# Row maxima split into bf16 high and low parts before they are turned and added to the scores

## The edit

VectorE writes the maxima in f32 as before (into a compact tile), then copies them to bf16 (the high parts) and subtracts that copy from the f32 values into bf16 (the low parts). Both parts lie beside each other in one 128-column tile, so that one turn moves both. The turn is a bf16 product with a bf16 identity, the turned parts are copied to a bf16 tile, and `pick_row` is bf16 with ones in two rows for each head, so that one product adds high and low part. The identity in bf16 and the second set of picking rows are built once at the start. The turn of batch 0 now waits for them.

```diff
-        negmax = sb("negmax", [P, NG, 32])
-        negmaxT = sb("negmaxT", [P, P])
+        negmax = sb("negmax", [P, NG, GH])
+        maxparts = sb("maxparts", [P, NG, 32], BF16)
+        maxpartsT = sb("maxpartsT", [P, P], BF16)
...
                         m = pe.matmul(ps[:, 4 + i, j * P:(j + 1) * P], pick_row[rows32, j, :],
-                                      negmaxT[rows32, :], start=False, stop=(j == GH - 1), tile_position=(i * 32, 0))
+                                      maxpartsT[rows32, :], start=False, stop=(j == GH - 1), tile_position=(i * 32, 0))
...
             def turn_max(b):
                 pe.wait_ge(max_s, b + 1)
-                pe.transpose(ps[:, B_NM, 0:P], negmax[:].rearrange("p i r -> p (i r)"), ident[:]).then_inc(nmT_ps, 1)
+                if first(b):
+                    pe.wait_ge(rows_ready, 1)
+                pe.matmul(ps[:, B_NM, 0:P], maxparts[:].rearrange("p i r -> p (i r)"), ident_bf[:],
+                          start=True, stop=True).then_inc(nmT_ps, 1)
...
-                act.copy(negmaxT[:], ps[:, B_NM, 0:P]).then_inc(nmT_sb, 1)
+                act.copy(maxpartsT[:], ps[:, B_NM, 0:P]).then_inc(nmT_sb, 1)
...
             def row_max(b):
 
                 dve.wait_ge(s_ps, b + 1)
+                for i in range(NG):
+                    m = dve.tensor_reduce(negmax[:, i, :], ps[:, i, :].rearrange("p (j n) -> p j n", j=GH),
+                                          AX_X, ALU.max, negate=True)
+                m.then_inc(max_f, 1)
+                dve.wait_ge(max_f, b + 1)
                 if not (isinstance(b, int) and b == 0):
                     dve.wait_ge(nmT_ps, b)
-                for i in range(NG):
-                    m = dve.tensor_reduce(negmax[:, i, 0:GH], ps[:, i, :].rearrange("p (j n) -> p j n", j=GH),
-                                          AX_X, ALU.max, negate=True)
-                m.then_inc(max_s, 1)
+                dve.tensor_copy(maxparts[:, :, 0:GH], negmax[:]).then_inc(max_hi, 1)
+                dve.wait_ge(max_hi, b + 1)
+                dve.tensor_tensor(maxparts[:, :, GH:2 * GH], negmax[:], maxparts[:, :, 0:GH], ALU.subtract
+                                  ).then_inc(max_s, 1)
...
-            did(dve.tensor_reduce(is_row[:], ident[:].rearrange("p (i r) -> p r i", i=NG)[:, 0:GH, :], AX_X, ALU.max))
+            did(dve.tensor_reduce(is_row[:], ident[:].rearrange("p (i r) -> p r i", i=NG)[:, 0:2 * GH, :], AX_X, ALU.max))
+            did(dve.tensor_copy(ident_bf[:], ident[:]))
...
-            dve.tensor_copy(pick_row[:], is_row[:].unsqueeze(2).to_broadcast([P, GH, P])).then_inc(rows_ready, 1)
+            dve.tensor_tensor(pick_row[:], is_row[:, 0:GH].unsqueeze(2).to_broadcast([P, GH, P]),
+                              is_row[:, GH:2 * GH].unsqueeze(2).to_broadcast([P, GH, P]), ALU.add
+                              ).then_inc(rows_ready, 1)
```

More of the change, by code:

```diff
@@ L74, in build_xattn_moe @@
         key_bias = sb("key_bias", [P, DC, 2])
-        is_row = sb("is_row", [P, GH])
-        pick_row = sb("pick_row", [P, GH, P])
+        is_row = sb("is_row", [P, 2 * GH])
+        ident_bf = sb("ident_bf", [P, P], BF16)
+        pick_row = sb("pick_row", [P, GH, P], BF16)
         earlier = sb("earlier", [P, P], BF16)
@@ L245, in build_xattn_moe @@
         s_ps = sem("scores_in_psum")
-        max_s = sem("negmax_done")
+        max_f = sem("negmax_done")
+        max_hi = sem("negmax_high_part_done")
+        max_s = sem("negmax_parts_done")
         nmT_ps = sem("negmaxT_in_psum")
@@ L1285, in _ @@
                 did(dve.memset(v_ext[par][:], 0.0))
-            did(dve.memset(negmax[:], 0.0))
+            did(dve.memset(maxparts[:], 0.0))
             dve.memset(picks[:], 0.0).then_inc(rank_ps, 1)
```

## The computation

```python
x = x + xattn(layernorm(x), ctx, ctx)           # 16 heads of 16 channels
#   scores = einsum('bhqd,bhkd->bhqk', qh, kh) * scale
#   probs  = softmax(scores, axis=-1)
#   out    = einsum('bhqk,bhkd->bhqd', probs, vh)
x = x + ffn(layernorm(x))
#   gate = softmax(x @ Wg + bg); top 2 of 8 experts, weights normalised
#   output += (gelu(x @ W1[e] + b1[e]) @ W2[e] + b2[e]) * weight of e
```

## The kernel as it stood

| | |
|---|---|
| time, median of 3 (lowest to highest) | 413.52 us (412.89 to 414.77) |
| profiled execution, time / span | 414.05 us / 411.7 us |
| PE busy | 387.0 us, 94% |
| DVE busy | 294.1 us, 71% |
| ACT busy | 238.3 us, 58% |
| POOL busy | 169.6 us, 41% |
| granted TensorE clock, mean | 0.99 of full speed |

### One profiled run, no edit

How to read it: one execution, slowest core, us unless ns; L and a number is a source line. 1 busy time by engine, 2 the same in 40 slices (tenths; PEclk the granted TensorE clock), 3 DMA queues, 4 the chain that set the end, 5 groups by cost and what they waited for, 6 DMA issues and landing times.

```text
span 411.7 us, 12816 instructions
## 1 busy us (share of the span) xinstructions
PE 387.0 (94%) x4323; PEld 355.3 (86%) x4324; DVE 294.1 (71%) x830; ACT 238.3 (58%) x520; POOL 169.6 (41%) x198
## 2 busy tenths in 40 slices
PE   6799999999999989998989999999999999999991
PEld 6688888888888867888989999999999999999991
DVE  5558887777788887588666578685959559578660
ACT  3387766655665643657545476665748447476450
POOL 4252311111111112217655656665654566546733
PEclk9899999999999999999999999999999999999997
DMA  7982111111111011157555136364462712223122
GB/s 206 372 309 64 43 40 41 41 41 53 38 52 40 28 29 53 54 159 202 154 143 143 40 52 205 83 154 143 125 164 48 246 31 43 44 33 52 44 39 25
DMA packets 33031, 39.91 MB, mean 97 GB/s; under 512 B 6684, under 2 KB 29160, under 8 KB 32872
## 3 DMA queue, kind: packets, MB, share of 16 engines
q1 hardware_dynamic: 23904, 29.04, 21.8%
q0 software_dynamic: 8448, 10.16, 13.7%
q10 hardware_dynamic: 648, 0.31, 0.3%
HBM read 31.03 MB, written 10.03 MB: 100 GB/s over the span
## 4 chain that ended last, share of the span: by engine, by line
PE 52%; DVE 15%; issue 14%; DMA 6%; POOL 6%; ACT 2%; POOLq 1%; SPq 0%; DVEq 0%
PE ps L689 6%; PE ps L692 5%; PE ps L693 5%; PE ps L662 5%; PE ps L667 5%; PE ps L663 5%; DMA out<-yw,put_idx 5%; DVE negmax L1013 5%; PE ps L497 2%; PE ps L503 2%; PE ps L488 2%; PE ps L678 2%; PE ps L714 2%; PE ps L470 2%; PE ps L464 2%
## 5 line engine op out<-in xcount | busy, mean ns | idle before, releaser
L921 ACT ACTIVATE h_chunk<-ps,bias_now 128x256 f32<-128x256 f32 x160 | 73.0, 474 | 87.2 <-PE ps L667 56.8
L1549 POOL DMA_INDIRECT out<-yw,put_idx x44 | 75.8, 1723 | 31.3 <-issue 24.3
L689 PE MATMUL ps<-w_hi,hT_lo 128*128 128x256 f32 x280 | 81.2, 290 | 0.9 <-DVE hT_lo L1426 0.3
L692 PE MATMUL ps<-w_lo,hT_hi 128*128 128x256 f32 x280 | 78.1, 279 | 0.0
L693 PE MATMUL ps<-w_hi,hT_hi 128*128 128x256 f32 x280 | 78.1, 279 | 0.0
L662 PE MATMUL ps<-xT_hi,w_hi 128*128 128x256 f32 x240 | 62.2, 282 | 0.1
L663 PE MATMUL ps<-xT_hi,w_lo 128*128 128x256 f32 x240 | 61.5, 279 | 0.0
L1426 DVE TENSOR_TENSOR hT_lo<-h_chunk,hT_hi 128x512 fp32r<-128x512 f32 x80 | 55.4, 693 | 2.7
L689 PEld LDWEIGHTS ps<-w_hi,hT_lo 128*128 128x128 f32 x280 | 52.5, 188 | 3.2 <-DVE hT_lo L1426 2.9
L840 ACT ACTIVATE pT<-ps 128x512 f32<-128x512 f32 x64 | 33.0, 602 | 35.7 <-PE ps L503 35.7
L692 PEld LDWEIGHTS ps<-w_lo,hT_hi 128*128 128x128 f32 x280 | 52.7, 188 | 0.0
(11 more groups left out here) (198 smaller groups left out, 726.8 us busy)
## 6 DMA issues: line engine op xcount, KB each, us to landing
w_raw<-in_L_ffn_W SPq DMA_DIRECT2D x18, 1024.0 KB, 5.8
ctxT<-in_ctx SPq DMA_DIRECT2D x16, 128.0 KB, 2.4
out<-x SPq DMA_DIRECT2D x16, 128.0 KB, 1.7
token_table<-xn SPq DMA_DIRECT2D x16, 128.0 KB, 1.7
x_all<-in_x SPq DMA_DIRECT2D x1, 1536.0 KB, 9.8
b_bc<-in_L_ffn_b SPq DMA_DIRECT2D x1, 1024.0 KB, 14.8
out<-yw,put_idx POOLq DMA_INDIRECT x44, 3.9
rows<-token_table,get_idx POOLq DMA_INDIRECT x40
```

The lines of the kernel that those rows point to most:

```text
L689: m = pe.matmul(y, h_lo_f, w2_hi[par][:, f, :], start=(f == 0), stop=False)
L692: pe.matmul(y, h_hi_f, w2_lo[par][:, f, :], start=False, stop=False)
L921: act.activation(h_chunk[:, f % 4, :], ps[:, HB[f % 4], 0:ITEM], ACT.Gelu_apprx_tanh, bias=bias_now[par][:, f:f + 1]).then_inc(h_act, 1)
L1549: pool.indirect_dma_start(out_rows, bass.IndirectOffsetOnAxis(put_idx[:, half:half + 1], 0), yw[half][:], None, bounds_check=N - 1, oob_is ...
```

## Expected

VectorE's loop from maxima to maxima was taken to bound the attention: 0.3 us more per batch over some 13 of 16 gave 413.5 + 3.9 - 1 = 416.4 us. It predicted 416.3 us, between 413.4 and 418.6 us.

## Measured

Change in run time: +1.7%.

The changed kernel took 420.39 us (median of 4 runs, 418.96 to 421.94), the kernel before 413.2 us on the same chip; the ratio is 1.0166, 95% interval 1.0124 to 1.0208. It is slower, and by 7.2 us instead of the 2.8 us that were forecast.

A forecast was written before the change was run, and what follows sets the result against it.

The forecast's parts named there:

- the loop of a batch: In the attention, VectorE closes each batch's cycle: maxima, their turn, the output's turn, residual, routing, back to the maxima; 8.94 us.
- TensorE's relief: Products adding the maxima, outside the loop: perhaps 0.6 us less per batch in bf16, so TensorE would wait longer for maxima.
- The price of one pair: Two dependent VectorE operations added to each batch's loop: estimated at 0.4 us for both, with 16 columns and semaphore hand-over.
- the shorter turn: TensorE's turn of the maxima, 0.321 us, in each batch's loop: may give back 0.1 us in bf16.
- The 1 us given back: Early batches where TensorE closes the cycle, and the last batch, where the products stand alone: about 1 us back.
- The strongest rival in the prediction: TensorE the true limit in more batches: about 0.3 us gained in ten, about 410.5 us; faster by over 0.5%: chance 0.12.

## Afterwards

### Why the direction was right and the size too small

**The main cause, VectorE's copy and subtraction in the loop of a batch, is shown.** With these two operations alone, in f32 and with TensorE's work as before, the kernel was 7.1 us slower (420.65 against 413.59 us, ratio 1.0169). With TensorE's bf16 part alone and without the pair it took 413.31 us (ratio 0.9998). Both together, the full change, gave ratios of 1.0166 and 1.021 in two sets of runs. The prediction had said that VectorE closes the cycle of a batch, through the turn of the maxima, the turn of the attention output, the residual and the routing, and that TensorE's relief lies outside that loop. The traces bear it out: VectorE goes from its other work into the maxima without a wait in both kernels, except for the first two batches, and TensorE's idle time before the turn grew from 3.2 to 11.1 us. A run that put about 0.56 us of useless products per batch back on TensorE left the 13 cycles from the third to the sixteenth maxima at 124.3 us, as they were in the full change. One reading was incomplete: after the maxima VectorE waits not only for the turn of the output but also about 0.6 us for the power on GpSimd. The change leaves that wait as it was.

**The price of one pair was right.** It was estimated at 0.4 us, less 0.1 us for a shorter turn. Each operation takes 0.17 to 0.18 us in the steady part, and both with their hand-overs add 0.41 us to a cycle with the f32 turn (9.35 against 8.94 us) and 0.32 us with the bf16 turn (9.26 us). The Trainium skill, "VectorE: DVE Perf Modes", section "The TRN2 errata", gives a measured fixed term of about 150 cycles at 0.96 GHz for one operation; with 16 columns that makes an estimate of 173 ns, and by that the trace agrees (175 ns for the subtraction).

**The steps that failed are in the sum.** It took 0.4 us for the pair in 13 batches (5.2 us), less 1.3 us for the shorter turn in the same batches, less 1 us that early batches and the last one would give back, and nothing for the rest of the kernel. Measured, the pair alone cost 7.1 us in place of 5.2, and TensorE's part alone gave nothing in place of 2.3 us. Term by term, the runs show this:

- The pair. From the first maxima to the last one-hots the pair alone added 6.45 us. The 13 cycles took 5.68 us more, and the stretches around them 0.77 us more. In the full change the 13 cycles took 124.25 us against 119.65 us before, 4.6 us more where 3.9 were forecast. Most grew by 0.32 us, but four grew by 0.40 to 0.70 us and one by 0.06 us. In the one of 0.70 us VectorE stood idle for 0.61 us in place of 0.23 us between dividing the output and adding the residual. What makes that was not tried.
- The shorter turn was right: with TensorE's part alone the 13 cycles were 1.37 us shorter.
- The 1 us given back is not there. It seems to be: the full change reached its third maxima 1.45 us sooner after the first (16.43 against 17.88 us). But the kernel before lost time there by its clock. TensorE's granted clock was 0.76 and then 0.90 over 15 to 25 us. With 64 tiny products at the start the same kernel kept its clock and needed 16.28 us. Against that the full change gives back nothing ahead of the third maxima, and 0.1 us behind the sixteenth. The last one-hots came 3.1 us later than before (181.77 against 178.68 us), near the forecast of 2.9 us, but that was luck. Against the execution without an early fall, from the first maxima on, it is 167.27 against 162.69 us: 4.6 us more.
- Nothing was put down for the clock later in the attention and for the experts. Both cost time.

**TensorE's clock near the end of the attention.** In the first profile of the changed kernel TensorE waited 1.28 us for the parts of the maxima and 1.77 us for the ranks of the routing, near 149 and 154 us, and then ran at half clock (granted 0.50, that is 1.2 of 2.4 GHz) for about 6 us; there the 16 products of the scores took 2.09 us instead of 1.15 us. In the kernel before these waits were 0.42 and 0.99 us and the clock held. From the first maxima to the last one-hots the profile with this fall took 169.31 us, the one without it 167.27 us, so the fall cost 2.0 us. With ten filler products in those two waits the time was 419.4 us against 421.8 us of the changed kernel on the same chip; the intervals overlap. The Trainium skill, "TensorE: Matmul & The Clock Gate", section "What's actually happening", says that the clock is gated by how busy TensorE has been; the trace agrees as far as the fall stands behind the longer waits, but the second profile had the same waits (1.29 and 1.77 us) and no fall.

**The experts.** Their code and data are the same, but from the last one-hots on they took 233.0 us before, 232.7 us with the pair alone, and 234.6 to 236.4 us in every version with bf16 products. VectorE waited longer there for the rows added to the output by indirect DMA, 20.0 to 21.7 us instead of 18.5 to 18.8 us, and the difference arises in the first 75 us. So TensorE's part alone reached the last one-hots 2.0 us earlier and lost 1.9 us behind them, and its ratio is 1.

**Open: why the experts take longer.** It is not the length of TensorE's program: with tiny products that restore the old length at all twelve places the experts' part was 234.6 and 236.1 us. It is not the place of the tiles in SBUF alone either, since the kernel before with 64 tiny products at its start, its tiles where they were, went from 233.0 to 234.4 us. The indirect transfers and the loads of 1 MB of weights come from different queues but use the same 16 DMA engines, and some start within a microsecond of each other (indirect ones at 199.0 and 201.0 us, loads at 200.2 and 200.7 us in the kernel before). A small shift may decide which of them waits; that is an argument and was not tried. These figures come from one profile for each version and two of the full change, whose experts' parts differ by 1.2 us between themselves; the times of a version spread by 1.6 to 5.5 us over its runs. So the total of 7.2 us is explained in its direction and in its largest part, and its division among the smaller terms is not certain.

The strongest rival in the prediction, that TensorE is the true limit in most batches and gives 3 us, is refuted from both sides: with TensorE's work unchanged the pair cost 7.1 us, and with TensorE's part alone the time stayed the same.

### What to carry to other kernels

An engine at 94% busy need not close the cycle: follow the engine that goes from batch to batch without a wait, and price an operation added to it in full, here 0.2 us for 16 columns, in every batch. A relief of the other engine then turns into waits. Ask what these waits do next, to the clock and to the transfers that start earlier, and look for it in stages that the diff does not touch. Before a gain between two profiles is put down to the change, compare the granted clock over the same stretch in both: here a gain of 1.45 us lay in the execution of the kernel before. A sum that comes out right can hold two errors of opposite sign.

### What the runs showed of the hardware that was not expected

TensorE's clock fell to half near the end of the attention in one of two profiles of the same program with the same waits, 1.3 and 1.8 us long with 3 us of products between them. An early fall, within 15 to 25 us, stood in three of ten profiles: in the kernel before, in the pair alone and in the full change with the old length. It cost 1.6 us in the kernel before (17.88 against 16.28 us). And the experts' part, with the same instructions, took 232.7 to 236.4 us, by what had run before it. 64 products of 32 columns put into idle time of the first 13 us of the kernel before made it 0.2% slower as a whole (ratio 1.0022, 1.0003 to 1.0042).
